# A Mamba block with adaptive layer norm and a routed feed-forward: the gate's Silu moved to another position of the loop

### What is the reference?

```python
mod = (_silu(L0_c) @ L0_wmod).reshape(4, 6, 1, -1)         # x is (4, 1024, 256)
h = _layernorm(x) * (1 + ca) + sa
x = x + ga * attn(h)                                        # attn, for one (b, l, d):
    h = layer_norm(x, norm_w, norm_b)
    xs, res = split(h @ in_proj_w)                          # 512 channels each
    xs = silu(causal_depthwise_conv(xs, conv_w, conv_b))    # 4 taps
    dr, Bm, Cm = split(xs @ x_proj_w)                       # 128, 16, 16
    delta = softplus(dr @ dt_proj_w + dt_proj_b)
    state = exp(delta * A) * state + delta * Bm * xs        # 16 states per channel, scan over l
    y = sum_n(state * Cm) + xs * D
    return (y * silu(res)) @ out_proj_w + residual
h = _layernorm(x) * (1 + cb) + sb
x = x + gb * (h + 0.3 * (expert_mlp(h) @ Wo + bo))          # expert picked for each b
```

### Which lines change?

`silu_g` goes from position 64 + 33 to 64 + 59 in `PRE_POS` (and `FIRST_POS`, which is built from it) and in `HEAD_POS`; `LAST_POS` keeps 64 + 28. `silu_x` of every section but the first is now followed by its own load of the exp and ln tables, since `silu_g`, which did that for both, isn't behind it any more. At position 59 there are also `res3` of the next section on TensorE, with `res3_out` on ScalarE at 60, and `hn` and `hnb` of the section after it on ScalarE at 58 and 60.

```diff
-    silu_x=33, silu_g=64 + 33, dr=35, drb=36, ...
+    silu_x=33, silu_g=64 + 59, dr=35, drb=36, ...
...
 LAST_POS = dict(PRE_POS, silu_g=64 + 28)
+HEAD_POS.update(silu_g=64 + 59)
...
                 if step == "silu_x":
...
                     else:
                         act.wait_ge(s_ppf, emptied(k, "conv3"))
                         nc.scalar.activation(xs[:, :, :], xs[:, :, :], ACT.Silu).then_inc(s_xs, 1)
+                        exp_and_ln()
                 if step == "silu_g":
                     act.wait_ge(s_ppf, emptied(k, "res3"))
                     nc.scalar.activation(sres[:, k % 2, :, :], sres[:, k % 2, :, :], ACT.Silu).then_inc(s_sres, 1)
                     exp_and_ln()
```

More of the change, by code:

```diff
@@ L38 @@
     conv2=26, conv2b=27, conv2c=28, conv2_out=29, conv3=29, conv3b=30, conv3c=31, conv3_out=32,
-    silu_x=33, silu_g=64 + 33, dr=35, drb=36, dr_out=37, bc=37, bcb=38, bc_out=39, dt0=39, dt0_out=40, dt1=40, dt1_out=41,
+    silu_x=33, silu_g=64 + 59, dr=35, drb=36, dr_out=37, bc=37, bcb=38, bc_out=39, dt0=39, dt0_out=40, dt1=40, dt1_out=41,
     ct=41, ct_out=42, softplus0=42, softplus0l=43, dt2=45, dt2_out=46, dt3=46, dt3_out=48, softplus1=49, softplus1l=50,
```

### What did one profiled run look like?

One profiled execution on the slowest core, in us unless ns is written; L12 is line 12 of the kernel. 1 busy time (PEld: TensorE's weight loads), 2 busy tenths in 40 slices (PEclk: granted clock), 3 DMA queues, 4 the chain that ended last, 5 costly groups with the idle time before them and its releaser, 6 DMA issues.

```text
span 1170.8 us, 13994 instructions
## 1 busy us (share of the span) xinstructions
PE 930.1 (79%) x4280; PEld 628.8 (54%) x4280; DVE 1014.8 (87%) x1306; ACT 718.7 (61%) x1161; POOL 924.7 (79%) x578
## 2 busy tenths in 40 slices
PE   4978667778688887978888897978888897667778
PEld 1344345435364466636665475636665475555666
DVE  3788989999999899999989999999989799989710
ACT  1464685557546876568666876568666866456342
POOL 5189799979998798869988798879988798769200
PEclk9988887988879898989899898989899898978889
DMA  5023211310153213221143202321133212311011
GB/s 152 9 80 95 81 46 46 117 46 24 45 163 104 83 37 104 90 72 47 55 131 121 84 32 100 99 73 41 56 117 108 83 55 86 126 72 36 1 45 36
DMA packets 64827, 87.79 MB, mean 75 GB/s; under 512 B 15722, under 2 KB 52590, under 8 KB 63726
## 3 DMA queue, kind: packets, MB, share of 16 engines
q1 hardware_dynamic: 61570, 86.89, 23.1%
q10 hardware_dynamic: 3184, 0.02, 0.2%
HBM read 70.80 MB, written 16.09 MB: 74 GB/s over the span
## 4 chain that ended last, share of the span: by engine, by line
PE 42%; DVE 18%; issue 17%; ACT 12%; POOL 9%; ACTq 1%; DMA 0%; DVEq 0%; POOLq 0%; SPq 0%
PE pH L1162 7%; DVE h L944 7%; DVE y L954 6%; PE pp L1235 5%; PE pp L1266 5%; POOL h L564 4%; PE pq L1332 4%; PE pq L1319 3%; PE pq L1374 2%; PE pY L1170 2%; ACT pA L678 2%; PE pp L1248 2%; PE pA L1319 1%; ACT L671 1%; POOL z L573 1%
## 5 line engine op out<-in xcount | busy, mean ns | idle before, releaser
L564 POOL TENSOR_TENSOR h<-du,b_bc 128x1024 f32<-128x1024 f32 x256 | 602.8, 2364 | 81.5 <-PE pH L1162 43.9
L678 ACT ACTIVATE pA<-delta,A_c 128x512 f32<-128x512 f32 x512 | 350.7, 692 | 201.1 <-DVE h L944 200.1
L1162 PE MATMUL pH<-ident,h 128*128 128x128 f32 x1536 | 258.4, 297 | 115.8 <-DVE y L954 79.4
L944 DVE TENSOR_TENSOR_SCAN h<-pA,carry,h 128x512 f32<-128x512 f32 x256 | 322.0, 1273 | 12.2 <-ACT pA L678 11.6
L944 DVE TENSOR_TENSOR_SCAN h<-pA,h 128x512 f32<-128x512 f32 x256 | 307.3, 1213 | 27.5 <-ACT pA L678 25.6
L954 DVE SCALAR_TENSOR_TENSOR y<-pH,C_t,y 128x512 f32<-128x512 f32 x384 | 281.2, 732 | 29.4 <-PE pH L1162 28.6
L1162 PEld LDWEIGHTS pH<-ident,h 128*128 128x128 f32 x1536 | 193.7, 152 | 205.4 <-DVE y L954 110.3
L573 POOL TENSOR_TENSOR z<-h,c_bc 128x512 f32<-128x512 f32 x128 | 163.0, 1273 | 47.8 <-DVE h L944 47.8
L1235 PE MATMUL pp<-hnT,w_in 128*128 128x512 f32 x248 | 124.6, 613 | 7.6 <-ACT hnT L725 4.1
L1248 PE MATMUL pp<-xpre,diag_w 128*128 128x512 f32 x224 | 108.5, 594 | 0.0
L1170 PEld LDWEIGHTS pY<-ident,z 128*128 128x128 f32 x512 | 69.2, 153 | 50.1 <-issue 28.1
(11 more groups left out here) (214 smaller groups left out, 1192.1 us busy)
## 6 DMA issues: line engine op xcount, KB each, us to landing
b_bc<-brow_d SPq DMA_DIRECT2D x64, 512.0 KB, 3.7
c_bc<-crow_d SPq DMA_DIRECT2D x64, 128.0 KB, 4.0
yg_d<-yg_s SPq DMA_DIRECT2D x7, 1024.0 KB, 4.2
yg_c<-yg_d SPq DMA_DIRECT2D x12, 512.0 KB, 5.6
w<-in_L_ffn_W SPq DMA_DIRECT2D x8, 512.0 KB, 4.0
x_t<-in_L_attn_x SPq DMA_DIRECT2D x7, 512.0 KB, 4.3
hx_d<-x_t SPq DMA_DIRECT2D x7, 512.0 KB, 2.9
hx_c<-hx_d SPq DMA_DIRECT2D x12, 256.0 KB, 5.5
```

The lines of the kernel that those rows point to most:

```text
L564: gp.tensor_tensor(h[:, i % HB, two, :], du[:, S % 2, two, :], b_bc[:, i // 2 % 2, i % 2:i % 2 + 1, :].to_broadcast((P, 2, TL)), ALU.mult) ...
L678: nc.scalar.activation(exp_place(i, dt), delta[:, S % 2, dt, :], ACT.Exp, scale=A_c[:, dt, n:n + 1]).then_inc(s_dA, 1)
L944: nc.vector.tensor_tensor_scan(h[:, i % HB, dt, :], exp_place(i, dt), h[:, i % HB, dt, :], first, ALU.mult, ALU.add).then_inc(s_scan, 1)
L1162: last = nc.tensor.transpose(pH[(NV * j + lt) % 2][:, dt * P:(dt + 1) * P], h[:, j % HB, dt, lt * P:(lt + 1) * P], ident[:, :])
```

### What were the times without the change?

| | us |
|---|---|
| time, median of 3 runs | 1167.92 |
| lowest and highest | 1166.26, 1174.42 |
| time of the profiled execution | 1172.57 |
| its span | 1170.8 |
| VectorE busy | 1014.8 (87%) |
| GpSimd busy | 924.7 (79%) |
| TensorE matmul busy | 930.1 (79%) |
| ScalarE busy | 718.7 (61%) |

### Faster or slower?

Slower: a run takes 2.2% more time than it did.

| | before | after |
|---|---|---|
| time, median, us | 1170.35 | 1195.71 |
| lowest and highest | 1166.26, 1174.42 | 1194.35, 1196.63 |
| span of the profiled execution | 1170.8 | 1194.2 |
| VectorE busy | 1014.8 | 1016.9 |
| ScalarE busy | 718.7 | 729.0 |

The ratio is 1.0219, 95% interval 1.019 to 1.0247: slower by 25.4 us between the medians (the kernel before was run once more beside the changed one, which moved its median), 23.4 us between the two profiled spans.

The account below looks back on a forecast made before the run. VectorE was taken to set the pace, GpSimd close behind; 1.8 to 2.9 us in each of seven sections, 13 to 20 together, less a quarter to a third, left about 12 us: 1180 us, range 1169 to 1190.

Parts of the forecast that it names:

- the added stall: Position 59: two table loads and a Silu, 4.46 us, hold up VectorE 1.8 to 2.9 us in each of seven sections.
- give-back: After the stalls GpSimd gets ahead and VectorE waits less for turned tiles: a quarter to a third comes off.
- Nothing is gained at position 33: Position 33: ScalarE's block shortens by one Silu, 1.89 us, worth next to nothing because VectorE has its own layer-norm block.
- Section 0's gain: Section 0 might gain a microsecond or two, since its gate Silu stands ahead of the convolution's.
- The other side: Shorter block at 33 lets later steps run earlier; slack before position 59 hides most of the new block: about 1160 us.

### Why was the prediction wrong?

The direction was right, the size was not: forecast 1180 us, range 1169 to 1190, measured 1195.7. The step that failed is the added stall, counted too low, with a give-back taken off it that did not come.

**The main cause.** At position 59 ScalarE now runs a table load, the gate's Silu and a second table load, 4.5 us in one piece, between two exponentials. VectorE has at most two ready exponentials in front of it and stands until the next one: its scans of positions 60 and 61 wait 20.3 us for exponentials, where they waited for none before. The delay against the kernel before grows by 21.4 us between positions 59 and 61, in sum over seven sections, of the 23.5 us by which the last scan is late. It is the place and not the loads: with both Silus at position 33 and the same separate loads the kernel took 1172.4 us, no different from before (ratio 1.0007), since VectorE has 7 us of layer-norm work there. With only a Silu of one element and its two loads at 59, 2.8 us, it took 1182.0 us; with an identity (a plain copy on ScalarE) of 1.9 us there in place of the Silu, which needs no loads and leaves the Silu out of the result, 1175.5.

**Nothing is gained at position 33 (right).** The prediction read there that VectorE's own block, and not ScalarE's, sets when the scans go on. The delay of the scans doesn't change from position 33 to 37 in any of sections 0 to 5.

**The stall in a section (right in mechanism and in section 3, mis-sized in the sum).** The forecast was 1.8 us at the scan of 60 and about one more at 61, because ScalarE still owes a copy and the layer norm's scaling. Section 3 shows 1.88 and 0.79, and in sections 2 to 5 the scans' delay against the kernel before grows by 2.85 to 2.98 us from position 59 to 61. But it was counted as 1.8 to 2.9 for all seven sections, 13 to 20 us. The two terms add up to 2.8, so the upper end was in fact the normal case, and sections 0 and 1 cost 4.3 us each. In section 3 VectorE does 1.68 us of the feed-forward's work (0.68, 0.75 and 0.25) just before the scan of 59, and sections 0 and 1 have no such work. That it covers part of the block is argued from this difference; no run took the work away. Section 6 costs only 1.07, because ScalarE has no layer norm left to scale. With that scaling moved a few positions ahead in the other sections, 2.9 fell to 1.0 us in sections 2 to 5 and the kernel to 1183.1 us; the same move in the kernel before changed nothing (ratio 0.9988, 0.9966 to 1.0011). The sum is 21.4 us against the 16.5 in the middle of the forecast.

**The give-back (wrong).** A quarter to a third, 4 to 5 us, was taken off because GpSimd would get ahead and VectorE wait less for turned tiles later. VectorE's waits for turned tiles grew from 28.6 to 35.5 us. Outside of positions 59 to 61 the delay grew by another 2.2 us net. In the first 16 positions of sections 2, 3 and 4 the delay does fall, by 1.4, 1.6 and 2.4 us. But it falls there by 1.6, 1.7 and 2.7 us as well in the kernel before with only the scaling moved, which has no block at 59 to recover from. So no run shows a give-back at this block: more slack on another engine did not make up for VectorE's idle time. Lost time came back only where VectorE had idled before: with both Silus at 33 section 6 lost 2.7 us and had them back five positions later, where VectorE had waited 0.54 to 0.86 us at four of these positions.

**Section 0's gain (right that it comes, its size and cause only in part).** The prediction allowed section 0 one or two microseconds, outside its sum, because the gate's Silu stood in front of the convolution's there. Section 0 got up to 7.8 us ahead. At positions 38 to 41, behind the shorter block, it gained 3.4 us. At positions 44 and 51 it gained 2.5 and 1.7 us where table loads at the softplus are gone. With both Silus at 33, the gate's still in front, these last two came alike, and it was 4.6 us ahead at position 56; so they come from the table load that is now written behind the convolution's Silu, and not from the Silu's move. Little of the lead lasts: GpSimd was busy for 47.92 us of the 48 from 143 to 191 us, VectorE waited behind it and was only 1.5 us ahead at position 59. With both Silus at 33 it was 0.25 us late there, with no block between. That these 1.5 us are within the one or two forecast is luck.

**Sum.** The forecast of +12 lacks 4.9 us of stall (21.4 less 16.5), the 4.5 us that were taken off, and 2.2 us elsewhere in the loop. Another 2 us lie between the profiled spans (23.4) and the medians (25.4), and 2.4 us are the median of the kernel before, from which the forecast counted: 1167.9 us then and 1170.35 with one run more.

**The other side.** The strongest way to a gain was that earlier projections and the slack before 59 would hide the new block, at 1160 us. The slack was there, as the identity of 1.9 us at 59 shows, which costs 0.05 to 0.17 us in sections 2 to 5. It doesn't reach 4.5 us.

**What stays open.** The first 16 positions of a section vary in length between runs: section 4 took 33.41 us there before and 31.0 after, 30.7 with the scaling moved in the kernel before, 33.44 with both Silus at 33. No run here isolates this. A delay read over a whole section carries it; the growth from position 59 to 61 is read across two positions and doesn't. The 2.2 us of delay outside of positions 59 to 61 have no cause shown either. TensorE's granted clock was a little lower after the change, 0.884 against 0.895 in the profiled executions, and TensorE was busy 8.8 us longer. The scans of 60 and 61 wait for ScalarE and not for TensorE, so the clock could have a part in those 2.2 us, and hardly in the 21.4.

### What carries over to other kernels?

A block on an engine that feeds the pacing engine costs its length, less the lead in the buffers, less the pacing engine's own other work in that place, and plus what else stands on the feeding engine just in front of the block and just behind it. Read all of these for each section separately, the first and last sections above all, since work that runs beside the scans in the middle ones is missing there. Put a long block where the pacing engine has a long block of its own, and take nothing off for catching up unless a row shows that the pacing engine would have idled.

Splitting two uses of a table set, so that each has loads of its own, was harmless where the loads were covered: 9.0 us of ScalarE at position 33 cost nothing, 4.5 us at position 59 cost 21.4 us in sum.

### What did the runs show of the hardware?

A table load took 1.283 us each time, and the next operation on ScalarE began at once: the load at 581.69 is over at 582.97, and the exponential starts at 582.99. The Trainium skill, page "ScalarE: Activation LUTs", section "What ACT_TABLE_LOAD costs", gives about 1283 ns for the load, which the trace agrees with, and about 1380 ns of drain for a switch to another set. That drain isn't to be seen here: the two loads and the Silu take 4.5 us from end to end, where 1.28 + 1.91 + 1.28 is 4.47. By the page's 2.66 us for each switch an estimate would have been 7.2 us; the measurement decides.

Table loads that nobody wrote can vanish with one that somebody writes. The kernel before has no load written behind the convolution's Silu in section 0. Its trace has five there that the kernel doesn't name, three in front of exponentials and two in front of the softplus's logarithm. With one written behind that Silu all five are gone, so that the kernel after has 63 loads and not 68 (55 before, seven more behind the convolution's Silu and six in front of the gate's). ScalarE is 10.3 us busier, which is eight loads of 1.28 us.
